# Graph attention with residual and layer norm: partial sums in contiguous halves, added by a transfer, and early work shared otherwise

### What does this kernel compute?

```python
h_prime = (x @ weight.T).reshape(n, heads, f_out)
alpha_src = jnp.sum(h_prime * att_src, axis=-1)
alpha_dst = jnp.sum(h_prime * att_dst, axis=-1)
C = alpha_src[None, :, :] + alpha_dst[:, None, :]
adj_t = adj_matrix.T[..., None]
tau = adj_t * jnp.exp(jnp.maximum(0.2 * C, C))
tau_sum = jnp.sum(tau, axis=1, keepdims=True)
att_weights = tau / tau_sum
z = jnp.einsum('mnh,nhf->mhf', adj_t * att_weights, h_prime)
gat = z.reshape(n, heads * f_out) + bias
x = _layernorm(x + gat, axis=-1)
```

### What does the change do?

- `raw` has, for each block, the 198 high sums and then the 198 low sums, each contiguous, instead of three sets of 66 high and 66 low; the products write PSUM in the same layout, so that a flag product's output has pieces of 33.
- The high and low sums of the first pass are added by an accumulating transfer inside SBUF on the GpSimd queue (behind cast 10), not by VectorE, and so is the residual of the first 64 features (behind cast 12). The bias transfer moves from behind cast 11 to behind cast 10.
- The first pass is ended in six steps at units 4 to 8 and 13 of the second pass, not in eight at units 4 to 11; the subtraction is one instruction instead of two.
- ScalarE makes the two comparisons of unit 4 early, does the copy of target piece 6 that VectorE did, and one of unit 6's comparisons. VectorE packs unit 1 before it scales the exponentials.
- From unit 30 on VectorE compares three units ahead instead of two; ScalarE empties the banks after the signs of unit 34 instead of 33.
- Each row of the adjacency in HBM (8192 bytes) is followed by 1280 bytes that no transfer reads.

```diff
+ROW_PAD = 320
+    LEAD_GROWS = (30,)
-    BIAS_BEHIND = 11
-    SUMS_AT = 1
-    FIRST_ENDS = 8
-    ENDS_AT = 4
+    ADDS_BEHIND = 10
+    SUMS_AT = 2
+    FIRST_ENDS = [4, 5, 6, 7, 8, 13]
+    RES_ADD_BEHIND = 12
...
-            return PAIRS[:1] if k >= EARLY_UNITS and k % 2 else PAIRS[:2]
+            return PAIRS[:1] if k >= EARLY_UNITS and k % 2 or k in (6,) else PAIRS[:2]
...
-        raw = hp[:, 0, 0:BLKS * SETS * 2 * PW].rearrange("p (b k c) -> p b k c", b=BLKS, k=SETS)
+        raw = hp[:, 0, 0:BLKS * SETS * 2 * PW].rearrange("p (b l c) -> p b l c", b=BLKS, l=2)
...
         def totals(own):
-            return raw[:, own, HP, 0:RW].rearrange("p b (h v) -> p b h v", h=HP)
+            return raw[:, own, 0, 2 * RW:3 * RW]
         def masked(own, k):
-            return raw[:, own, 0:HP, k * VW:(k + 1) * VW]
+            return raw[:, own, 0, k * RW:(k + 1) * RW]
...
-                    nc.tensor.matmul(ps[:, b, HP * 2 * PW:SETS * 2 * PW].rearrange("p (l h v) -> p l h v", l=2, h=HP),
+                    nc.tensor.matmul(block_sums(b)[:, :, 2 * RW:3 * RW].rearrange("p l (h v) -> p l h v", h=HP),
...
-                        last = nc.tensor.matmul(ps[:, b, h * 2 * PW:(h + 1) * 2 * PW].rearrange("p (l w) -> p l w", l=2),
-                                                mask8[:, k % NMASK, h, j, m], v[:, :, h * PW:(h + 1) * PW],
+                        last = nc.tensor.matmul(block_sums(b)[:, :, 0:2 * RW].rearrange("p l (k h v) -> p l k h v", k=2, h=HP)[:, :, :, h, :],
+                                                mask8[:, k % NMASK, h, j, m],
+                                                v[:, :, h * PW:(h + 1) * PW].rearrange("p l (k v) -> p l k v", k=2),
...
             copy_target(4, 6)
-            copy_target(5, 7)
+            early_sign(EARLY_UNITS)
...
+            copy_target(5, 7)
...
+            copy_target(6, 2)
             copy_target(7, 3)
...
+            early_sign(EARLY_UNITS)
             high_parts(1)
-            for k in range(EARLY_UNITS, TOTAL):
+            for k in range(EARLY_UNITS + 1, TOTAL):
...
-            dve.wait_ge(dbc_ready, 7)
-            nc.vector.tensor_copy(d_bc[:, 3, 0:PIECE], ps[:, 2, :]).then_inc(dbc_vector, 1)
...
+            def compared_to(k):
+                return k + 1 + LEAD + sum(k >= grows for grows in LEAD_GROWS)
...
                 if at == 0:
-                    dve.wait_ge(sums_out, BLKS)
-                    last = nc.vector.tensor_tensor(raw[:, :, :, 0:PW], raw[:, :, :, 0:PW], raw[:, :, :, PW:2 * PW], ALU.add)
+                    dve.wait_ge(parts_added, 16)
+                    last = nc.vector.scalar_tensor_tensor(total, total, FLAG, masked(everything, 0), ALU.mult, ALU.subtract)
...
-                elif at == 6:
-                    dve.wait_ge(res_biased, 16)
-                    dve.wait_ge(first_end, 6)
-                    last = nc.vector.tensor_tensor(y[:, :, 0:HP * FO], y[:, :, 0:HP * FO], x_res[:, :, 0:HP * FO], ALU.add)
                 else:
-                    dve.wait_ge(first_end, 7)
+                    dve.wait_ge(res_added, 16)
...
+            dve.wait_ge(negated, len(NEGATED_AT) + 1)
+            pack_unit(1)
...
             for k in range(max(2, len(PACKS_AT)), TOTAL):
-                compare_unit(k + LEAD)
+                for n in range(compared_to(k - 1), compared_to(k)):
+                    compare_unit(n)
...
-                pool.dma_start(adj_unit(u), adj[u]).then_inc(a_loaded[u], 16)
+                pool.dma_start(adj_unit(u), adj[u, :, 0:UT * OWN].rearrange("p (j m) -> p j m", j=UT)).then_inc(a_loaded[u], 16)
...
-                if n == BIAS_BEHIND:
+                if n == ADDS_BEHIND:
+                    pool.wait_ge(sums_out, BLKS)
+                    pool.dma_start(raw[:, :, 0, :], raw[:, :, 1, :], accum_op=ALU.add).then_inc(parts_added, 16)
...
+                if n == RES_ADD_BEHIND:
+                    pool.wait_ge(first_end, 5)
+                    pool.wait_ge(res_biased, 16)
+                    pool.dma_start(y[:, :, 0:HP * FO], x_res[:, :, 0:HP * FO], accum_op=ALU.add).then_inc(res_added, 16)
```

More of the change, by code:

```diff
@@ L224, in gat_residual_layernorm @@
         res_biased = sem("res_biased")
+        parts_added = sem("parts_added")
+        res_added = sem("res_added")
         zeros_ready = sem("zeros_ready")
@@ L238, in block_sums, with by_head @@
         def block_sums(b):
-            return ps[:, b, 0:SETS * 2 * PW].rearrange("p (k c) -> p k c", k=SETS)
+            return ps[:, b, 0:SETS * 2 * PW].rearrange("p (l c) -> p l c", l=2)
         def totals(own):
-            return raw[:, own, HP, 0:RW].rearrange("p b (h v) -> p b h v", h=HP)
+            return raw[:, own, 0, 2 * RW:3 * RW]
         def masked(own, k):
-            return raw[:, own, 0:HP, k * VW:(k + 1) * VW]
+            return raw[:, own, 0, k * RW:(k + 1) * RW]
+        def by_head(sums):
+            return sums.rearrange("p b (h v) -> p b h v", h=HP)
         def weights_of(own, i):
@@ L338, in open_block @@
                 elif b == 2:
-                    pe.wait_ge(dbc_vector, 3)
+                    pe.wait_ge(dbc_scalar, 5)
                 elif b == 3:
-                    pe.wait_ge(dbc_scalar, 5)
+                    pe.wait_ge(dbc_scalar, 6)
                 elif b == 4:
@@ L409, in copy_target, with early_sign @@
                 nc.scalar.copy(d_bc[:, h, half * PIECE:(half + 1) * PIECE], ps[:, bank, :]).then_inc(dbc_scalar, 1)
+            turn = [0] * TOTAL
+            def early_sign(k):
+                j, h = scalar_pairs(k)[turn[k]]
+                turn[k] += 1
+                act.wait_ge(s_copied, k * UT // CH // S_CHUNKS + 1)
+                act.wait_ge(dbc_vector, h + 1)
+                act.wait_ge(dbc_scalar, h + 1)
+                last = sign(k, j, h)
+                if turn[k] == len(scalar_pairs(k)):
+                    last.then_inc(signs_ready, 1)
             copy_target(0, 2)
-            turn = [0] * TOTAL
             for c in range(CHUNKS):
@@ L424, in _ @@
                     if at == c:
[L425 to L432, removed]
+                        early_sign(k)
             copy_target(4, 6)
-            copy_target(5, 7)
+            early_sign(EARLY_UNITS)
             act.wait_ge(shifted, 1)
@@ L464, in _ @@
             nc.scalar.activation(e12[:, QC:SC, 1], s_shift[:, QC:SC], ACT.Exp, scale=0.2).then_inc(exps_ready, 1)
+            early_sign(EARLY_UNITS)
             high_parts(1)
-            for k in range(EARLY_UNITS, TOTAL):
+            for k in range(EARLY_UNITS + 1, TOTAL):
                 if k == UNITS:
-                    act.wait_ge(dbc_vector, 3)
+                    act.wait_ge(dbc_scalar, 6)
                 signs(k)
                 for n in range(2, CAST_FROM):
-                    if k == max(PART_UNIT[n] - 3, EARLY_UNITS + n - 2):
+                    if k == max(PART_UNIT[n] - 3, EARLY_UNITS + n - 1):
                         high_parts(n)
@@ L486, in scale_group @@
                                          scale=rstd[:, o:o + 1]).then_inc(y_scaled, 1)
-            act.wait_ge(first_end, FIRST_ENDS)
+            act.wait_ge(first_end, len(FIRST_ENDS))
             for b0, nb in GROUPS:
@@ L491, in _ @@
                     act.wait_ge(sums_done, BLKS + b + 1)
-                    nc.scalar.copy(raw[:, b, :, PW:2 * PW], block_sums(b)[:, :, PW:2 * PW]).then_inc(low_out, 1)
+                    nc.scalar.copy(raw[:, b, 1, :], block_sums(b)[:, 1, :]).then_inc(low_out, 1)
             for e in range(SCALAR_NORMS):
@@ L667, in compare_unit @@
                 if k == UNITS:
-                    dve.wait_ge(dbc_scalar, 5)
-                    dve.wait_ge(dbc_vector, 3)
+                    dve.wait_ge(dbc_scalar, 6)
                 compare(k, vector_pairs(k)).then_inc(compared, 1)
@@ L678, in end_first_pass @@
                 if at == 0:
-                    dve.wait_ge(sums_out, BLKS)
-                    last = nc.vector.tensor_tensor(raw[:, :, :, 0:PW], raw[:, :, :, 0:PW], raw[:, :, :, PW:2 * PW], ALU.add)
+                    dve.wait_ge(parts_added, 16)
+                    last = nc.vector.scalar_tensor_tensor(total, total, FLAG, masked(everything, 0), ALU.mult, ALU.subtract)
                 elif at == 1:
+                    dve.wait_ge(weights_ready, 1)
                     dve.wait_ge(first_end, 1)
-                    for h in range(HP):
-                        last = nc.vector.scalar_tensor_tensor(total[:, :, h, :], total[:, :, h, :], FLAG, masked(everything, 0)[:, :, h, :],
-                                                              ALU.mult, ALU.subtract)
+                    last = nc.vector.tensor_tensor(by_head(total), by_head(total), weights_of(everything, 0), ALU.mult)
@@ L686, in end_first_pass @@
                 elif at == 2:
-                    dve.wait_ge(weights_ready, 1)
                     dve.wait_ge(first_end, 2)
-                    last = nc.vector.tensor_tensor(total, total, weights_of(everything, 0), ALU.mult)
```

(30 more changed lines are left out.)

### Where does the old version spend its time?

How to read it: one execution, slowest core, us unless ns; L and a number is a source line. 1 busy time by engine, 2 the same in 40 slices (tenths; PEclk the granted TensorE clock), 3 DMA queues, 4 the chain that set the end, 5 groups by cost and what they waited for, 6 DMA issues and landing times.

```text
span 231.5 us, 7378 instructions; the slowest of 8 cores (229.8 to 231.5 us)
## 1 busy us (share of the span) xinstructions
PE 212.1 (92%) x3301; PEld 204.1 (88%) x3301; DVE 210.8 (91%) x311; ACT 195.4 (84%) x220; POOL 29.1 (13%) x56
## 2 busy tenths in 40 slices
PE   6999999599999999999996999799899999999920
PEld 6689848599999999999996999799899999999920
DVE  1489989999999999999869999999999999997793
ACT  2279967799999999999994999999999999991340
POOL 2037619400000000000000031000000000000111
PEclk9998999999999999999999999999999999999985
DMA  6999999999999999999992118020202112000002
GB/s 169 251 328 88 74 73 80 85 89 89 81 85 91 86 88 85 89 87 88 88 118 55 20 36 108 0 50 6 45 3 50 21 33 44 5 3 3 3 23 68
DMA packets 10528, 16.72 MB, mean 72 GB/s; under 512 B 896, under 2 KB 4224, under 8 KB 10496
## 3 DMA queue, kind: packets, MB, share of 16 engines
q0 software_dynamic: 6656, 10.81, 51.6%
q1 hardware_dynamic: 3696, 5.31, 8.1%
q10 hardware_dynamic: 144, 0.13, 0.2%
HBM read 38.47 MB, written 0.52 MB: 168 GB/s over the span
## 4 chain that ended last, share of the span: by engine, by line
ACT 36%; PE 29%; DVE 23%; issue 8%; DMA 2%; POOLq 0%; POOL 0%; DVEq 0%; ACTq 0%
ACT mask L403 31%; PE ps L369 15%; PE ps L365 8%; DVE mask L543 7%; DVE mask L532 5%; ACT vals L445 3%; PE ps L312 3%; PE ps L292 2%; DVE fbuf L659 2%; ACT hp L419 2%; DMA w_att<-in_weights 2%; DVE vals L648 1%; DVE hp L680 1%; DVE hp L753 1%; DVE fbuf L625 0%
## 5 line engine op out<-in xcount | busy, mean ns | idle before, releaser
L369 PE MATMUL ps<-vals,mask 128*128 128x132 f16 x2048 | 180.1, 219 | 0.0
L403 ACT ACTIVATE mask<-d_bc,s_all 128x1024 fp8e4<-128x1024 f32 x158 | 166.6, 1154 | 0.0
L369 PEld LDWEIGHTS ps<-vals,mask 128*128 128x128 fp8e4 x2048 | 159.0, 96 | 0.0
L365 PE MATMUL ps<-vals,adj_low 128*128 128x132 f16 x512 | 90.0, 221 | 4.3 <-DVE mask L543 4.2
L365 PE MATMUL ps<-vals,x_all 128*128 128x132 f16 x512 | 89.7, 221 | 1.9 <-DVE mask L543 1.8
L532 DVE TENSOR_SCALAR mask<-d_bc,neg_s 128x1024 fp8e4<-128x1024 f32 x98 | 70.2, 741 | 0.1
L365 PEld LDWEIGHTS ps<-vals,adj_low 128*128 128x128 fp8e4 x512 | 49.2, 96 | 5.2 <-DVE mask L543 2.9
L365 PEld LDWEIGHTS ps<-vals,x_all 128*128 128x128 fp8e4 x512 | 49.2, 96 | 2.3 <-DVE mask L543 2.3
L543 DVE SCALAR_TENSOR_TENSOR mask<-mask,x_all 128x1024 int32<-128x1024 int32 x32 | 38.6, 1212 | 3.3 <-DMA x_all<-in_adj 3.3
L543 DVE SCALAR_TENSOR_TENSOR mask<-mask,adj_low 128x1024 int32<-128x1024 int32 x32 | 38.8, 1214 | 0.2 <-ACT hp L419 0.2
L877 POOL DMA_DIRECT2D vals<-fbuf x7 | 3.7, 534 | 146.1 <-DVE fbuf L659 146.1
(11 more groups left out here) (88 smaller groups left out, 72.6 us busy)
## 6 DMA issues: line engine op xcount, KB each, us to landing
adj_low<-in_adj POOLq DMA_DIRECT2D x16, 256.0 KB, 27.9
x_all<-in_adj POOLq DMA_DIRECT2D x16, 256.0 KB, 60.6
x_all<-in_xT SPq DMA_DIRECT2D x6, 512.0 KB, 10.1
vals<-fbuf POOLq DMA_DIRECT2D x7, 264.0 KB, 2.9
x_all<-in_xT SPq DMA_DIRECT2D x4, 256.0 KB, 8.0
x_res<-in_x_own SPq DMA_DIRECT2D x1, 512.0 KB, 8.6
x_res<-bias_bc POOLq DMA_DIRECT2D x1, 512.0 KB, 6.5
out<-y SPq DMA_DIRECT2D x2, 192.0 KB, 2.2
```

What stands on the lines that cost most here:

```text
L365: nc.tensor.matmul(ps[:, b, HP * 2 * PW:SETS * 2 * PW].rearrange("p (l h v) -> p l h v", l=2, h=HP), adj_unit(u)[:, j, m], v.rearrange("p ...
L369: last = nc.tensor.matmul(ps[:, b, h * 2 * PW:(h + 1) * 2 * PW].rearrange("p (l w) -> p l w", l=2), mask8[:, k % NMASK, h, j, m], v[:, :, ...
L403: return nc.scalar.activation(mask8[:, k % NMASK, h, j, :], d_bc[:, i * HP + h, :], ACT.Sign, bias=s_all[:, at:at + 1], saturate=False)
```

### How long did it take before?

| | before |
|---|---|
| time, median of 3 runs | 234.89 us (234.03 to 246.35) |
| the profiled execution's own time | 233.19 us |
| its span, slowest core | 231.5 us (cores 229.8 to 231.5 us) |
| TensorE busy | 212.1 us, 92% |
| VectorE busy | 210.8 us, 91% |
| ScalarE busy | 195.4 us, 84% |
| mean granted clock | 0.975 of full speed |
| TensorE waits for packed flags (VectorE), all | 11.3 us in 10 waits, weight loads and products counted apart |
| adjacency transfers, rate from 50 to 120 us | 86 to 90 GB/s written, transfer engines busy throughout |

### What was predicted before the run?

The prediction took TensorE's gaps, set by VectorE's order of work, to bound the kernel. It summed 0.2 + 1.9 + 0.1 = 2.2 us off 234.9 us and forecast 232.6 us, range 229.4 to 236.0 us.

### Faster or slower?

New time over old: 1.0063, so slower.

The changed kernel took 235.5 us against about 234 us of the kernel before: 0.63% slower (ratio 1.0063, 95% interval 1.0033 to 1.0094). In some executions of both kernels cores ran at a lower clock throughout (the changed kernel then takes about 250.6 us), and the comparisons here leave those out.

The account below looks back on a forecast made before the run.

Parts of the forecast that it names:

- the bad case: Start of pass two: accumulating transfers end late, VectorE stands some 3 us, adjacency 3 us later, 240.5 us; over 2% slower: 0.09.
- only its gaps can be won or lost: About 34 to 221 us: TensorE works through 64 units of masked products, so only its idle gaps can change the time.
- Copy and comparison moved off VectorE early: First stage, 34 to 50 us: VectorE loses a 0.6 us copy and one unit 6 comparison to idle ScalarE; 0.2 us saved.
- Late adjacency: End of pass one: the adjacency transfer times packing of units 30 and 31; padded rows move the same bytes; counted 0.
- Adds moved to transfers: Start of pass two: adds leave VectorE and subtractions merge, 2.5 us off VectorE; about 1.9 us of TensorE's time comes back.
- Last epilogue: End of the kernel: the epilogue keeps its length, except that a fused subtraction saves 0.1 us.
- The feared wait for the accumulating transfer: Start of pass two: accumulating transfers end later than the first step and next cast need, so VectorE stands some 3 us.

### Why the prediction missed

The forecast was 232.6 us within 229.4 to 236.0 us; measured were 235.5 us, inside the range, but on the other side of the kernel before (ratio 1.0063, interval 1.0033 to 1.0094). Two of its sums are off by a little: 234.9 less 2.2 us is 232.7 us, and the bad case of 3 and 3 us more is 240.9, not 240.5 us. The 234.9 us that it started from came out nearer 234.0 us over more runs. None of this changes the outcome.

**The main cause.** The new PSUM layout cuts a flag product's output into 4 pieces of 33 columns, and each flag product then takes longer: one adjacency and two flag products take 180.00 ns in place of 174.17 ns, 6.0 us in all over 1,024 such triples. The layout put alone into the kernel before gave 180.00 ns and ratio 1.0060, all of the slowdown. The changed kernel with the old PSUM layout put back gave 174.17 ns and 0.9963. With the changed layout kept, but its columns sorted so that a flag product's output is 2 pieces of 66, it gave 174.17 ns and 0.9958.

**The step that failed** is the first one: that "only its gaps can be won or lost" between 34 and 221 us. TensorE was at work in 50 to 115 us without a gap, so any nanosecond on a product counted 3,072 times, and the change rewrote the output pattern of every product. The sum had no term for it, and the bad case spoke only of transfers. The missing term is +6.0 us. That the time still fell inside the range is luck: on the average core 3.0 of the 6 us are hidden by gaps that closed, part of them only because the products were slower.

**Copy and comparison moved off VectorE early, counted 0.2 us:** the early gaps were 3.2 us before and after, so nothing came of it (with the new layout but without the moved work they were 3.0 us). With the old PSUM layout put back they did shrink to one gap of 2.2 us, but the granted clock fell to 0.50, 1.2 GHz, behind it and took back 1.6 us.

**Late adjacency counted 0:** the padded rows changed no rate that can be seen (86 GB/s against 87 GB/s; 86 GB/s also with unpadded rows and the new layout). The last adjacency transfer landed at 121.9 to 123.6 us with padded rows, at 120.9 to 122.9 us before, and at 122.2 to 123.6 us with unpadded rows and the new layout. The padding was never run by itself, so "nothing" is argued from these figures. But the gap at the change of pass (2.3 us on the slowest core before) is absent on six of the eight cores (three before), and also on six with the layout alone: slower products reach it later. The prediction held it fixed.

**Adds moved to transfers, counted 1.9 us:** the gaps behind 135 us, 2.3 to 2.4 us by the starts of the products, fell to nothing. But not through this alone: the layout by itself brought them down to 1.0 to 1.1 us. With the old PSUM layout put back, where products are fast, one gap of 0.4 us was left there, so 1.9 us had come back and this step was right in kind and size. That run moves the adds and compares further ahead at once; which of the two gives how much was not run.

**Last epilogue, counted 0.1 us:** 10.3 us from the start of the last product to the end before, 10.2 us after, about as counted. With the layout and its single subtraction alone it was 9.9 us; why the rest of the change gives 0.3 us back is open.

**The feared wait for the accumulating transfer** came: VectorE waited 2.04 us for it, and it took 8.8 us from issue to landing. It cost TensorE nothing: TensorE had no gap there, as flags were ready ahead.

So the balance on core 4, from first to last product, is +5.9 us of work and -2.3 us of gaps. Between the slowest cores of the two profiles, which set the time, it is +5.9 us of work, -4.7 us of gaps and 1.1 us from a later first product, 2.3 us in all.

**What in the cut costs** is shown by series of bare products: 132 columns as 2 x 66, with halves 198 columns apart, take 58.33 ns, as 4 x 33 60.00 ns even when each piece begins at an even column; 136 columns take 59.17 ns as 2 x 68 and as 4 x 34, 128 columns 55.83 ns as 2 x 64, 4 x 32 and 8 x 16. The cost is the odd length, not the number of pieces, as far as these lengths tell; 132 columns in more than two even pieces were not run. The Trainium skill, "Advanced Engine Details and Errata", PSUM Cachelines, says that cache lines hold two FP32 values and that "Every two consecutive elements should be contiguous for best throughput". The series agree with that, 33 leaving one element without its neighbour; the same section says that any pattern that isn't contiguous slows a product significantly, and with that they don't agree, as 2 x 66 apart and 8 x 16 cost nothing. That the pair is the reason isn't proven by the series: pieces of 33 in the fp16 input cost the same 1.7 ns with a whole output. In the kernel a flag product pays 2.9 ns, in the series 1.7 to 2.0 ns. The difference lies in the form of before: its triple takes 174.17 ns in the kernel and 176.67 ns (3 x 58.89) in the series, while that of the change takes 180.00 ns in both. Why stays open.

### What carries over to other kernels?

Where one engine is busy without gaps, price first what a change does to its own instructions, even if it is "only" an output pattern: multiply by their number before looking at gaps. Keep the pieces of a matmul's operands at an even length; sorting the columns by head kept high and low in contiguous halves with pieces of 66, and the kernel took 0.9958 of the time of the kernel before. Gaps aren't additive: slowing the busy engine closes gaps elsewhere, so a loss shows up smaller than it is, and undoing it gives back less than expected.

### What did the runs show of the hardware?

- Output pieces of odd length (33) cost 1.7 to 2.0 ns on a product of 132 columns in series, 2.9 ns in the kernel. A distance between two halves of 66 costs nothing, nor do four even pieces at 136 columns or eight at 128.
- Merging two early gaps (1.5 and 1.3 us, clock still at 1.00) into one of 2.2 us was followed by 1.2 GHz (granted 0.50), on all eight cores of the changed kernel with the old PSUM layout; in the changed kernel itself a gap of 2.0 us was not, nor a gap of 2.2 us on two cores of the kernel with pieces sorted by head. Fewer idle microseconds gave no more products.
- A mean duration of a pipelined product (221 against 224 ns) hides a slowdown of 3.3% that the count of products in a window shows at once (1123 against 1087 in 65 us).
